# One matrix product of 129 columns per tile for degrees and messages, in the first stage of a four-layer graph kernel

## The diff under test

The buffer `hu` gets a column of ones ahead of the 256 columns of each tile, 257 in all, set once before the stage. One product of 129 columns then gives the degree (column 0) and the messages of a tile, so the product with `ones` goes. Four tiles of 129 columns do not fit into one bank of 512, so a group's results lie in two banks, two tiles in each; the second pair of message banks is not there, and the gather of a group waits until VectorE has used the messages of the group before it. The degrees of a group lie in two banks, so two of the three small steps of VectorE become two instructions each.

```diff
--- before.py
+++ after.py
@@ -358,7 +358,8 @@
         adj_f = [carve(GW) for _ in range(2)]
         xn = [carve(GW) for _ in range(2)]
         xT = [carve(GW) for _ in range(2)]
-        hu = [carve(2 * GW) for _ in range(2)]
+        HW1 = 2 * P + 1
+        hu = [carve(G4 * HW1).rearrange("p (t d) -> p t d", t=G4) for _ in range(2)]
         tmp = [carve(GW) for _ in range(2)]
         deg = [carve(3 * G4) for _ in range(2)]
         with nc.Block() as block:
@@ -367,8 +368,9 @@
             xn_ready, xn_turned, xT_ready = sem("p1_xn_ready"), sem("p1_xn_turned"), sem("p1_xT_ready")
             hu_summed, hu_ready, msg_summed, msg_used = sem("hu_summed"), sem("hu_ready"), sem("msg_summed"), sem("msg_used")
             deg_steps, added, x1_ready = sem("deg_steps"), sem("p1_added"), sem("x1_ready")
-            BTURN, BDEG = PS[0], PS[1]
-            BHU, BMSG = [PS[2:4], PS[4:6]], PS[6:8]
+            hu_one = sem("hu_one")
+            BTURN, BMSG = PS[0], [PS[1], PS[6]]
+            BHU = [PS[2:4], PS[4:6]]
 
             @block.sync
             def _(sp):
@@ -405,13 +407,10 @@
                 def gather(g, p):
                     pe.wait_ge(hu_ready, g * 2 + 2)
                     pe.wait_ge(adj_cast, g + 1)
-                    wait(pe, msg_used, g - 1)
-                    wait(pe, deg_steps, g * 3)
+                    wait(pe, msg_used, g)
                     for j in range(G4):
-                        at = adj_f[p][:, j * P:(j + 1) * P]
-                        pe.matmul(BDEG[:, j:j + 1], at, ones[:, 0:1], start=True, stop=True)
-                        last = pe.matmul(BMSG[p][:, j * P:(j + 1) * P], at, hu[p][:, 2 * j * P:(2 * j + 1) * P],
-                                         start=True, stop=True)
+                        last = pe.matmul(BMSG[j // 2][:, j % 2 * (P + 1):(j % 2 + 1) * (P + 1)], adj_f[p][:, j * P:(j + 1) * P],
+                                         hu[p][:, j, 0:P + 1], start=True, stop=True)
                     last.then_inc(msg_summed, 1)
 
                 def body(g, p):
@@ -424,6 +423,7 @@
 
                 pe.wait_ge(early_loaded, 16 * len(early))
                 pe.wait_ge(rows_made, 6)
+                pe.wait_ge(hu_one, 2)
                 pipeline(pe, body)
 
             @block.scalar
@@ -442,7 +442,8 @@
                         for h in range(2):
                             act.wait_ge(hu_summed, g * 2 + h + 1)
                             wait(act, msg_used, g - 1)
-                            act.copy(hu[p][:, h * GW:(h + 1) * GW], BHU[p][h][:, :]).then_inc(hu_ready, 1)
+                            act.copy(hu[p][:, 2 * h:2 * h + 2, 1:HW1],
+                                     BHU[p][h][:, :].rearrange("p (t d) -> p t d", t=2)).then_inc(hu_ready, 1)
 
                 pipeline(act, body)
 
@@ -455,18 +456,22 @@
 
                 def back(g, p):
 
-                    m, n = BMSG[p], BDEG[:, 0:G4]
+                    n = [bank[:, 0:P + 2:P + 1] for bank in BMSG]
                     d = [deg[p][:, i * G4:(i + 1) * G4] for i in range(3)]
                     dve.wait_ge(msg_summed, g + 1)
-                    dve.tensor_scalar(d[0], n, 1.0, None, ALU.max).then_inc(deg_steps, 1)
-                    dve.wait_ge(deg_steps, g * 3 + 1)
+                    for h in range(2):
+                        dve.tensor_scalar(d[0][:, 2 * h:2 * h + 2], n[h], 1.0, None, ALU.max).then_inc(deg_steps, 1)
+                    dve.wait_ge(deg_steps, g * 5 + 2)
                     dve.reciprocal(d[1], d[0]).then_inc(deg_steps, 1)
-                    dve.wait_ge(deg_steps, g * 3 + 2)
-                    dve.scalar_tensor_tensor(d[2], n, 0.0, d[1], ALU.is_gt, ALU.mult).then_inc(deg_steps, 1)
-                    dve.wait_ge(deg_steps, g * 3 + 3)
+                    dve.wait_ge(deg_steps, g * 5 + 3)
+                    for h in range(2):
+                        dve.scalar_tensor_tensor(d[2][:, 2 * h:2 * h + 2], n[h], 0.0, d[1][:, 2 * h:2 * h + 2],
+                                                 ALU.is_gt, ALU.mult).then_inc(deg_steps, 1)
+                    dve.wait_ge(deg_steps, g * 5 + 5)
                     for j in range(G4):
-                        last = dve.scalar_tensor_tensor(tmp[p][:, j * P:(j + 1) * P], m[:, j * P:(j + 1) * P], d[2][:, j:j + 1],
-                                                        hu[p][:, (2 * j + 1) * P:(2 * j + 2) * P], ALU.mult, ALU.add)
+                        msg = BMSG[j // 2][:, j % 2 * (P + 1) + 1:(j % 2 + 1) * (P + 1)]
+                        last = dve.scalar_tensor_tensor(tmp[p][:, j * P:(j + 1) * P], msg, d[2][:, j:j + 1],
+                                                        hu[p][:, j, P + 1:HW1], ALU.mult, ALU.add)
                     last.then_inc(msg_used, 1)
                     x = X[:, bass.ds(g * GW, GW)]
                     dve.wait_ge(msg_used, g + 1)
@@ -486,6 +491,8 @@
                         stats(g - 1)
 
                 link = Chain(dve, bn_chain)
+                for p in range(2):
+                    dve.memset(hu[p][:, :, 0], 1.0).then_inc(hu_one, 1)
                 for g in range(2):
                     masks(g, g)
                 dve.wait_ge(act_setup, 3)
```

## What the kernel has to compute

```python
def _L0_gnn_ref(x, adj, W_msg, W_upd, bias):       # x: layer-normed, (64, 128, 128)
    a = adj.astype(x.dtype)
    h = jnp.einsum('bnf,fu->bnu', x, W_msg)
    msg_sum = jnp.einsum('bij,biu->bju', a, h)
    deg = jnp.sum(a, axis=1)
    messages = jnp.where(deg[..., None] > 0, msg_sum / jnp.maximum(deg, 1.0)[..., None], 0.0)
    out = jnp.einsum('bnf,fu->bnu', x, W_upd) + messages + bias
    return jax.nn.relu(out)
...
x = x + _L0_gnn_ref(_layernorm(x, axis=-1), adj, L0_gnn_W_msg, L0_gnn_W_upd, L0_gnn_bias)
```

## Where the time went without the edit

| what | value |
|---|---|
| time, median of 3 runs | 1678.17 us |
| profiled execution, its own time | 1678.43 us |
| its span in the trace | 1676.7 us |
| TensorE (PE) busy over the span | 1418.2 us, 85% |
| VectorE (DVE) busy over the span | 1302.1 us, 78% |
| ScalarE (ACT) busy over the span | 968.7 us, 58% |
| first message product of the stage starts | 44.8 us after the start of the span |
| last statistics of the stage start | 121.59 us after the start of the span |

### Profiler output for the unedited kernel

The page is one execution under the profiler, slowest core; times in us unless marked ns, Lnnn a source line. Parts: engine busy times, 40 slices in busy tenths (PEclk is TensorE's granted clock), DMA queues, the critical chain, the costliest instruction groups (busy, mean ns, idle before and its releaser), DMA issues. The chain is left out here.

```text
span 1676.7 us, 21945 instructions
## 1 busy us (share of the span) xinstructions
PE 1418.2 (85%) x6987; PEld 794.3 (47%) x7073; DVE 1302.1 (78%) x2941; ACT 968.7 (58%) x1460; POOL 407.8 (24%) x325
## 2 busy tenths in 40 slices
PE   1984999999997967978988988888888888889874
PEld 1763566666664733434444444444444444444442
DVE  7788554454453779889999999999998999999865
ACT  4741333323334634477678678677677687687675
POOL 4000000000000110034334333333333333333455
PEclk9995999999997979999999999999999999999986
DMA  4410000000000000000000000000000000000000
GB/s 123 108 52 1 1 1 1 1 1 1 1 1 1 1 1 1 1 1 7 1 7 7 1 7 7 1 7 6 3 7 1 7 7 1 7 7 1 7 7 14
DMA packets 27440, 17.39 MB, mean 10 GB/s; under 512 B 3242, under 2 KB 25018, under 8 KB 27322
## 3 DMA queue, kind: packets, MB, share of 16 engines
q1 hardware_dynamic: 25210, 11.75, 2.5%
q10 hardware_dynamic: 2112, 4.19, 0.9%
HBM read 11.74 MB, written 4.19 MB: 10 GB/s over the span
## 5 line engine op out<-in xcount | busy, mean ns | idle before, releaser
L1299 PE MATMUL ps<-WP,work 128*128 128x512 bf16 x2218 | 564.3, 383 | 85.3 <-ACT work L1442 23.5
L1299 PEld LDWEIGHTS ps<-WP,work 128*128 128x128 bf16 x2304 | 206.8, 98 | 377.9 <-DVE work L1622 70.9
L833 ACT ACTIVATE work<-ps,c,sc 128x512 f32<-128x512 f32 x128 | 99.5, 778 | 243.7 <-PE ps L792 242.4
L855 DVE SCALAR_TENSOR_TENSOR work<-ps,nc,WB 128x512 f32<-128x512 f32 x128 | 95.9, 751 | 157.9 <-PE ps L797 157.2
L1622 DVE SCALAR_TENSOR_TENSOR work<-ps,work 128x512 f32<-128x512 f32 x240 | 178.5, 744 | 19.5 <-ACT work L1454 6.2
L1622 DVE SCALAR_TENSOR_TENSOR EX<-ps,work,EX 128x512 f32<-128x512 f32 x224 | 167.1, 746 | 28.4 <-PE ps L1299 13.8
L1622 DVE SCALAR_TENSOR_TENSOR M<-ps,work,M 128x512 f32<-128x512 f32 x224 | 167.0, 746 | 21.6 <-PE ps L1299 11.4
L1245 POOL TENSOR_TENSOR work<-work 128x512 f32<-128x512 f32 x64 | 83.0, 1297 | 377.4 <-DVE work L1635 377.4
L1440 ACT ACTIVATE work<-ps,work 128x1024 bf16<-128x1024 bf16 x96 | 106.8, 1113 | 99.0 <-PE ps L1279 99.0
L804 PEld LDWEIGHTS ps<-Wo,work 128*128 128x128 f32 x1024 | 133.0, 191 | 59.0 <-issue 50.9
L1238 POOL TENSOR_TENSOR work<-EX 128x512 f32<-128x512 f32 x64 | 82.8, 1294 | 259.8 <-ACT EX L1483 259.5
(11 more groups left out here) (298 smaller groups left out, 2227.4 us busy)
## 6 DMA issues: line engine op xcount, KB each, us to landing
work<-in_adj_dram SPq DMA_DIRECT2D x16, 256.0 KB, 3.0
out_dram<-work SPq DMA_DIRECT2D x16, 256.0 KB, 2.3
W<-in_L_ffn_W_dram SPq DMA_DIRECT2D x2, 512.0 KB
Wo<-in_L_ffn_Wo_dram SPq DMA_DIRECT2D x1, 512.0 KB
WtS<-in_L_ffn_Wt_dram SPq DMA_DIRECT2D x1, 256.0 KB
Wc<-in_L_ffn_Wc_dram SPq DMA_DIRECT2D x1, 256.0 KB
Wg<-in_L_ffn_Wg_dram SPq DMA_DIRECT2D x1, 256.0 KB
Wd<-in_L_ffn_Wd_dram SPq DMA_DIRECT2D x1, 256.0 KB
```

The costliest lines, as they stand in the source:

```text
L833: act.activation(h1[e % 2], PS[1 + e % 2][:, :], ACT.Relu, bias=c1[:, e:e + 1], scale=sc1[:, e:e + 1]).then_inc(h1_ready, 1)
L855: dve.scalar_tensor_tensor(h2[e % 2].rearrange("p (t n) -> p t n", n=P), PS[3 + e % 2][:, :].rearrange("p (t n) -> p t n", n=P), nc2[:, e: ...
L1299: last = pe.matmul(PS[u % CB4][:, :], OHT[q % 2][:, k * P:(k + 1) * P], WP[:, part, :], start=(part == 0), stop=(part == 2))
```

## Forecast, written ahead of the run

The prediction took TensorE to set the first stage's pace before the change and VectorE after it. It summed 9.1 - 3.2 + 0.9 = 6.8 us of gain, left half a microsecond for friction, and predicted 1671.9 us, range 1670.0 to 1674.6.

## Measured

Change in run time: -0.4%.

The kernel after takes 1671.74 us (median of 7 runs, 1670.22 to 1673.78) against 1678.49 us (7 runs, 1677.93 to 1678.94): a ratio of 0.996, with a 95% interval of 0.9949 to 0.9971, or 6.75 us less. The profiled execution took 1670.71 us, with a span of 1668.8 us.

The account below looks back on a forecast made before the run.

Parts of the forecast that it names:

- friction at the start: At the start: an allowance of half a microsecond left for friction.
- A gather takes half the time without the second product: TensorE's gather in the first stage: from 1.78 to about 0.89 us a group with single products.
- The first gather ends 0.89 us earlier: Before the first group: the gather ends 0.89 us earlier, counted as 0.9 us of gain.
- All of VectorE's waits go: Inside the first stage: VectorE becomes the limit and its waits of 0.69 us a group, 9.1 us in all, go.
- VectorE's extra instructions cost 0.2 us a group: VectorE in the first stage: two more small instructions a group at 0.1 us each, 3.2 us in 16 groups.
- One pair of message banks costs nothing: Message banks: a 0.9 us gather fits in some 2.6 us of VectorE work left after the messages are used.
- TensorE might lose its full clock with the new pauses: First stage, the slower case: group 8 us in place of 5, kernel about 1720 us; chance of slower 0.04.

## Afterwards

### Why the prediction was right, and which terms were off

**The main cause.** Before the change TensorE set the pace of the first stage: a group of four graphs took 4.98 us, and VectorE waited 0.69 us of it for the gather. The separate degree product took half of that gather. Without it TensorE needs 4.08 us a group, VectorE stops waiting, and the stage runs at VectorE's own pace of 4.32 us. With that product alone put back into the changed kernel the group took 4.98 us again and the kernel 1682.08 us, beside 1679.63 us for the kernel before on the same chip. So the gain of 6.75 us comes from the removed product, and not from the new layout, from VectorE's steps or from the banks.

**The forecast.** The prediction said 1671.9 us, a gain from the waits (9.1 us) and from the first gather (0.9 us) less the cost of VectorE's two extra small instructions a group (3.2 us), 6.8 us in all, with half a microsecond taken off for friction at the start. The time was 1671.74 us. The single terms:

- *A gather takes half the time without the second product: right.* A degree product and a message product together took 0.45 us a tile before; the product of 129 columns takes 0.22 us (four tiles in 0.89 us, the number that was forecast for a group's gather). TensorE's own group fell from 4.98 to 4.08 us. That the halved time is that of a load of 128 columns is not shown: with a product of only one column of weights added to the changed kernel, a tile took more than before the change, not less (0.54 us, and 1687.86 us for the kernel).
- *The first gather ends 0.89 us earlier: right.* From its first product to VectorE's first step it took 1.17 us (44.48 to 45.65) in the changed kernel and 2.06 us before (44.61, the line below, to 46.67). The moment at which the first gather starts is another matter: it lay between 43.38 and 45.48 us in six profiled executions, and with the degree product put back the first step came at 45.44 us, earlier than without it. So the 0.13 us beyond 0.89 us of the first step's gain of 1.02 us are within what varies anyway.

```profile
44.61 0.28 PE L412 MATMUL ps<-ones,work 128*128 128x1 f32 x2
```

- *All of VectorE's waits go: right.* The changed kernel shows one wait for the gather, 9.8 us before the first group, and none behind it. With 0.68 us of VectorE's work left out of a group, the stage got 3.74 us shorter in the changed kernel and no shorter in the old one (72.45 against 72.44 us), which is what a moved limit looks like.
- *VectorE's extra instructions cost 0.2 us a group: this term was mis-sized.* The forecast had taken it from four instructions of 345 ns that fill 1.13 us in the kernel before; the row is this one:

```profile
87.02 1.13 DVE L468 SCALAR_TENSOR_TENSOR work<-ps,work 128x128 f32<-128x128 f32 x4
```

The first small step and the messages of a group in the changed kernel:

```profile
80.21 0.22 DVE L463 TENSOR_SCALAR work<-ps 128x2 f32<-128x2 f32 x2
...
80.94 1.13 DVE L473 SCALAR_TENSOR_TENSOR work<-ps,work 128x128 f32<-128x128 f32 x4
```

Two of 149 ns fill 0.22 us, so the second starts some 0.07 us behind the first, and the time from the first small step to the messages grew from 0.61 us (86.41 to 87.02) to 0.73 us (80.21 to 80.94): 0.12 us. Some of even that came back, since VectorE without a wait starts the next group's first step at 49.97 us while the row maximum (49.38 us, 0.68 us long) is still running, an overlap of 0.09 us. VectorE's period is 4.32 us where the old one held 4.98 - 0.69 = 4.29 us of work, so the net is 0.03 us a group, some 0.5 us in place of 3.2 us. The Trainium skill, page "VectorE: DVE Perf Modes", section "The DRAIN you can't avoid", says that the next instruction waits until the pipeline is empty, and that one which nothing holds starts earlier; the trace agrees with the second half, by the 0.07 us.
- *The stage's gain was therefore larger than forecast, 9.47 us and not 6.8 us, and the whole kernel did not keep all of it.* In the two profiled executions 7.9 us are left at the end. The stores of the last stage show where: the first one is 10.1 us earlier than before (781.41 against 791.51 us), the fourteenth of sixteen 9.64 us (1594.13 against 1603.77 us), the last 7.78 us (1659.56 against 1667.34 us). So most of the loss lies in the last 80 us, far behind the change. There it is the profiled execution of the kernel before that is unusually short: it took 63.57 us from the fourteenth store to the last, and the other five profiled kernels, one of them without the change, 64.90 to 65.43 us. Nothing ties the loss to the change: the part behind the first stage, the same code in all, took 1555.1 to 1559.5 us over six profiled executions, and both ends of that range are of kernels without the change. What makes that part vary was not tested. The hit to 0.2 us thus owes something to luck: a gain underrated by 2.7 us and a remainder that happened to give back about as much.
- *One pair of message banks costs nothing: right, but only because the gather got short.* In the changed kernel the banks hold every gather from the sixth on until VectorE has used the messages before it, and the last one waits 3.19 us; each still ends before VectorE is done with the group before it, so VectorE never waits. With the degree product put back, the gather of the last group waited 2.04 us, VectorE then waited 1.62 us for it, and the stage became 1.83 us longer than before the change, about 1.1 us of it because TensorE's granted clock fell from 1.00 to 0.50 within that gather.
- *TensorE might lose its full clock with the new pauses: not while it mattered.* The granted clock was 1.00, the level of 2.4 GHz, from 42 to 100 us, as before. The pauses in that time were short: TensorE's group grew from 4.08 to 4.32 us once the banks held it. The long waits came in the last two groups (0.43 and 3.19 us), and behind them the clock did fall: it averaged 0.67 from 108 to 112 us and 0.50, the level of 1.2 GHz, from 112 to 116 us. The last gather was through by then (108.12 + 1.13 = 109.25 us). With the degree product put back the fall came within the last gather, after a wait of 2.04 us, and a tile there took 0.86 us, about twice as long. So the fall that the prediction feared does occur behind such a wait, and the changed kernel was spared it in this stage because its last gather is short. That the wait is what brought the fall fits these rows; no run varied it alone.

### What to carry to other kernels

If the engine that waits is idle 0.69 us a group, shortening the engine that it waits for by 0.89 us gains at most those 0.69 us: read the other engine's own work per group first, since it is the next limit. A sum that uses the same weights as another product can ride in it as one more column, and what that saves here is a whole pair of load and product, 0.22 us a tile, though the product had only one column. A buffer given up is free only as long as its reader still has more work left than the refill takes, and that was tightest in the last round of the loop here.

### What was not expected of the hardware

- Two independent small VectorE instructions of 149 ns started about 0.07 us apart, so the second costs half of its listed duration.
- A product with one column of weights between products with 128 columns of weights made a tile slower than one with the full 128 columns did: 0.54 against 0.45 us, with 0.12 us for the small pair and 0.42 us for the large one behind it, which takes 0.22 us without it. The load of the small weights did get shorter (0.09 us for its two records, against 0.30 us). The Trainium skill, page "TensorEngine Tiling (Array Packing)", section "Key Properties", says that a change of the tiling mode drains TensorE; a drain at each change between the two sizes would fit these rows, but no run here shows that the mode changed.
- With the degree product put back, a wait of 2.04 us ahead of the last gather was followed by a fall of the granted clock from 1.00 to 0.50 within that gather, which then took 3.10 us in place of 1.98 us: of the 1.83 us by which the stage grew, the clock accounts for about 1.1 us.
- The unchanged remainder of the kernel took between 1555.1 and 1559.5 us in six profiled executions, a spread of two thirds of the gain: an effect of a few microseconds is safer read in its own stage than in the total.
